# Sending normalised rows to the experts: one staging buffer in place of three, one batch per step

**Trace summary.** How to read it: one execution, slowest core, us unless ns; L and a number is a source line. 1 busy time by engine, 2 the same in 40 slices (tenths; PEclk the granted TensorE clock), 3 DMA queues, 4 the chain that set the end, 5 groups by cost and what they waited for, 6 DMA issues and landing times. The chain is left out here.

```text
span 533.6 us, 10870 instructions
## 1 busy us (share of the span) xinstructions
PE 410.4 (77%) x2626; PEld 355.1 (67%) x2627; DVE 278.9 (52%) x1084; ACT 218.3 (41%) x500; POOL 253.6 (48%) x292
## 2 busy tenths in 40 slices
PE   2878999998887979798719925788888888877762
PEld 2756778776676768676508824677777777766652
DVE  1526666665566666556608748443343344424552
ACT  0246676654454555444314231244443444432210
POOL 1436775445556575566630730044454444453343
PEclk9989999999798999979658967998898899879886
DMA  7963342223224333322341213044334444228884
GB/s 200 236 200 119 103 136 66 63 79 107 72 90 124 96 88 101 91 62 85 115 142 49 88 53 80 20 121 135 113 113 132 118 123 121 80 66 211 242 223 121
DMA packets 48006, 61.17 MB, mean 115 GB/s; under 512 B 6782, under 2 KB 38849, under 8 KB 47842
## 3 DMA queue, kind: packets, MB, share of 16 engines
q1 hardware_dynamic: 40338, 45.24, 31.4%
q0 software_dynamic: 6144, 14.75, 8.4%
q10 hardware_dynamic: 1488, 0.75, 0.5%
HBM read 34.37 MB, written 20.51 MB: 103 GB/s over the span
## 5 line engine op out<-in xcount | busy, mean ns | idle before, releaser
L1048 POOL DMA_INDIRECT expert_rows<-returned,row_to x64 | 62.5, 976 | 100.7 <-ACT returned L1116 62.6
L462 POOL TENSOR_SCALAR ctx_norm<-ctx_raw,rstd,minus_mean_rstd 125x192 f32<-125x192 f32 x96 | 47.3, 505 | 57.1 <-issue 22.2
L96 POOL DMA_INDIRECT token_rows<-send,send_rows x56 | 55.9, 999 | 35.2 <-DVE send_rows L236 20.1
L456 POOL TENSOR_TENSOR rstd<-var_eps,minus_half 128x5 f32<-128x5 f32 x39 | 46.3, 1187 | 42.2 <-DVE var_eps L530 41.3
L740 PE MATMUL s_ps<-ctx_norm_t,q_t 97*112 97x375 f32 x128 | 50.5, 520 | 2.2 <-ACT probs L645 1.2
L622 ACT ACTIVATE ctx_norm_t<-x2t_ps 97x750 f32<-97x750 f32 x32 | 25.5, 797 | 48.3 <-PE x2t_ps L750 37.6
L792 PE MATMUL ct_ps<-probs_t,ctx_norm 125*97 125x112 f32 x384 | 42.8, 261 | 0.0
L1432 PE MATMUL g_ps<-gate_up_hi,tile_t_hi 128*128 x128 | 41.2, 322 | 1.3 <-DVE tile_t_lo L1195 1.3
L792 PEld LDWEIGHTS ct_ps<-probs_t,ctx_norm 125*97 125x97 f32 x384 | 39.6, 166 | 0.1
L1195 DVE TENSOR_TENSOR tile_t_lo<-d_ps,tile_t_hi 128x512 fp32r<-128x512 f32 x32 | 22.1, 692 | 33.3 <-ACT tile_t_hi L1098 23.1
L1432 PE MATMUL g_ps<-gate_up_hi,tile_t_lo 128*128 x128 | 38.3, 299 | 0.0
(11 more groups left out here) (204 smaller groups left out, 1157.1 us busy)
## 6 DMA issues: line engine op xcount, KB each, us to landing
ctx_raw<-in_ctx_in SPq DMA_DIRECT2D x32, 281.2 KB
returned<-token_rows SPq DMA_DIRECT2D x64, 129.0 KB
returned<-expert_rows SPq DMA_DIRECT2D x16, 448.0 KB, 6.6
out<-x_sb SPq DMA_DIRECT2D x8, 448.0 KB, 3.4
x_sb<-in_x SPq DMA_DIRECT2D x1, 3136.0 KB, 26.3
x_norm_all<-x_norm SPq DMA_DIRECT2D x28, 112.0 KB
send<-x_norm_all SPq DMA_DIRECT2D x28, 112.0 KB
stage<-in_gate_up_t SPq DMA_DIRECT2D x8, 320.0 KB, 3.4
```

Source lines behind the costliest of these rows:

```text
L96: nc.gpsimd.indirect_dma_start(token_rows, bass.IndirectOffsetOnAxis(ap=slots[:, j, k:k + 1], axis=0), rows[0:T, j, :], None, bounds_check ...
L456: nc.gpsimd.tensor_tensor(RS[:, j, :], VE[:, j, :], HALF[:, :], ALU.pow).then_inc(rstd_ready, 1)
L462: nc.gpsimd.tensor_scalar(X2N[:, (i + 3) % 4, t, 0:DC], RAW[:, (i + 3) % 4, t, :], RS[0:KP, j, t:t + 1], NM[0:KP, j, t:t + 1], ALU.mult, A ...
L1048: nc.gpsimd.indirect_dma_start(expert_rows, bass.IndirectOffsetOnAxis(ap=DEST[:, p % 4, k:k + 1], axis=0), YO[:, p % 2, k, :], None, bound ...
```

**Timings so far.**

| what | value |
|---|---|
| median of 3 runs | 503.64 us (501.54 to 503.99) |
| span of the profiled execution, first to last instruction | 533.6 us |
| its mean granted TensorE clock | 0.894 |
| busy: TensorE, VectorE, ScalarE, GpSimd | 410.4, 278.9, 218.3, 253.6 us |
| first load of the second block | 276.98 us into the span |

**Reference program.**

```python
x = x + cross_attention(layernorm(x), ctx)          # layer norms, q k v, softmax over 375 rows, output matrix
xn = layernorm(x)
scores = sigmoid(xn @ gate_w.T + lb_bias)           # 8 experts
topw, topi = top_k(scores, 2)
for e in range(8):                                  # each token counts for its 2 experts
    sel = (topi == e).any(-1)
    wmean = mean of the normalised weights of the tokens that chose e
    out += where(sel, mlp_e(xn) * wmean, 0)
x = x + out + shared_mlp(xn)                        # mlp: silu(x gate) * (x up), then down
```

**Patch.** The buffers XN and XNA and the four slots go. A tile SEND holds the rows of batches 0 to 23, SEND_LAST those of 24 to 31, and ScalarE writes each normalised row there at once, from where TensorE transposes it and the indirect DMA reads it. SLOT holds the target rows of all 32 batches, so nothing is overwritten while a send is under way. SP's two copies per batch are gone, with their semaphores. GpSimd sends batch i - 14 in step i, and at the end of the first block waits until the 24 batches have landed. The loop of three turns is written out, so that all 44 steps are straight-line code on each engine. The diff, cut to its core:

```diff
-        SEND = sb("send", [128, GROUP, SW])
+        SEND_LAST = sb("send_last", [128, 2 * GROUP, SW])
...
-        SLOT = sb("send_rows", [T, GROUP, 2], I32)
-        SEND_LAST = sb("send_last", [128, GROUP, SW])
-        SLOT_LAST = sb("send_rows_last", [T, GROUP, 2], I32)
+        SLOT = sb("send_rows", [T, B, 2], I32)
...
+        def row(b):
+            return (SEND, b) if b < B - 2 * GROUP else (SEND_LAST, b - (B - 2 * GROUP))
+
+        def send(b):
+            rows, at = row(b)
             for k in range(2):
-                nc.gpsimd.indirect_dma_start(token_rows, bass.IndirectOffsetOnAxis(ap=slots[:, j, k:k + 1], axis=0),
-                                             rows[0:T, j, :], None, bounds_check=E * R - 1, oob_is_err=False)\
-                    .then_inc(sent[j], 16)
+                nc.gpsimd.indirect_dma_start(token_rows, bass.IndirectOffsetOnAxis(ap=SLOT[:, b, k:k + 1], axis=0),
+                                             rows[0:T, at, :], None, bounds_check=E * R - 1, oob_is_err=False)\
+                    .then_inc(sent, 16)
...
-            for j in range(GROUP):
-                if slots is SLOT:
-                    need(dve, sent[j], 32 * s, r, 10 ** 6, 32)
-            nc.vector.tensor_copy(slots[:, :, 0], CMAX[:, :]).then_inc(slot_ready, 1)
...
+            nc.vector.tensor_copy(SLOT[:, blk, 0], CMAX[:, :]).then_inc(slot_ready, 1)
...
-            XN = s1("x2_norm", [T, 2, D])
             XNS = s1("xn_t", [128, DT, BLOCK])
-            XNA = s1("x2_norm_all", [T, B - GROUP, D])
+            SEND = s1("send", [128, B - 2 * GROUP, SW])
...
             def steps(eng, step, first=-5):
-                for i in range(first, LEAD):
-                    step(i, 0)
-                with eng.Fori(0, TURNS) as r:
-                    for i in range(LEAD, LEAD + GROUP):
-                        step(i, r)
-                for i in range(LEAD + GROUP * TURNS, LAST):
+                for i in range(first, LAST):
                     step(i, 0)
...
-                    if valid(i - 3):
-                        b = i - 3
-                        need(sp, xn_ready, b + 1, r, B)
-                        last_ones = isinstance(r, int) and b >= B - GROUP
-                        sp.dma_start(SEND_LAST[0:T, b % 4, 0:D] if last_ones else XNA[:, b + GROUP * r, :],
-                                     XN[:, b % 2, :]).then_inc(xna_full[b % 2], 16)
-                    if valid(i - 11):
-                        b = i - 11
-                        need(sp, xna_full[b % 2], 16 * (b // 2 + 1), r, 16 * B // 2, 32, apart=True)
-                        if b < GROUP and isinstance(r, int):
-                            sp.wait_ge(zeroed, 16 * E)
-                        need(sp, sent[b % 4], 32 * (b // 4), r, 10 ** 6, 32)
-                        sp.dma_start(SEND[0:T, b % 4, 0:D], XNA[:, b + GROUP * r, :]).then_inc(send_full[b % 4], 16)
...
-                    for first, js in ((14, (0, 1)), (15, (2,)), (16, (3,))):
-                        s = (i - first) // 4
-                        if i % 4 == first % 4 and 0 <= s < NB - 2:
-                            for j in js:
-                                need(pool, slot_ready, 4 * (s + 1), r, 4 * NB, 4, apart=True)
-                                need(pool, send_full[j], 16 * (s + 1), r, 16 * NB, 16, apart=True)
-                                send(j, SEND, SLOT)
+                    if 0 <= i - 14 < B - 2 * GROUP:
+                        b = i - 14
+                        need(pool, slot_ready, 4 * (b // GROUP + 1), r, 4 * NB, 4)
+                        need(pool, xn_ready, b + 1, r, B)
+                        send(b)
 
                 steps(pool, step)
+                pool.wait_ge(sent, 32 * (B - 2 * GROUP))
...
                         need(act, nm_ready, i + 5, r, 10 ** 6)
-                        need(act, xnt_done, b - 1, r, B)
-                        need(act, xna_full[b % 2], 16 * (b // 2), r, 16 * B // 2, 32)
-                        nc.scalar.activation(XN[:, b % 2, :], X[:, b + GROUP * r, :], ACT.Identity,
+                        if b == B - 1:
+                            act.wait_ge(zeroed, 16 * E)
+                        rows, at = row(b)
+                        nc.scalar.activation(rows[0:T, at, 0:D], X[:, b + GROUP * r, :], ACT.Identity,
...
+                        rows, at = row(b)
                         for kt in range(DT):
                             last = nc.tensor.transpose(tr_ps[:, kt * T:(kt + 1) * T],
-                                                       XN[:, b % 2, kt * 128:(kt + 1) * 128], ID[0:T, 0:T])
+                                                       rows[0:T, at, kt * 128:(kt + 1) * 128], ID[0:T, 0:T])
...
-                for j in range(GROUP):
-                    sp.wait_ge(sent[j], 32 * NB)
+                sp.wait_ge(sent, 32 * B)
...
-                pool.wait_ge(slot_ready, 4 * (NB - 1))
-                for j in range(GROUP):
-                    send(j, SEND, SLOT)
-                pool.wait_ge(slot_ready, 4 * NB)
-                for j in range(GROUP):
-                    send(j, SEND_LAST, SLOT_LAST)
+                for s in (NB - 2, NB - 1):
+                    pool.wait_ge(slot_ready, 4 * (s + 1))
+                    for b in range(GROUP * s, GROUP * (s + 1)):
+                        send(b)
```

More of the change, by code:

```diff
@@ L80, in attention_and_experts @@
         BEFORE = sb("before", [128, E, E])
-        SEND = sb("send", [128, GROUP, SW])
+        SEND_LAST = sb("send_last", [128, 2 * GROUP, SW])
         TOKEN = sb("token_ids_sb", [T, B])
-        SLOT = sb("send_rows", [T, GROUP, 2], I32)
-        SEND_LAST = sb("send_last", [128, GROUP, SW])
-        SLOT_LAST = sb("send_rows_last", [T, GROUP, 2], I32)
+        SLOT = sb("send_rows", [T, B, 2], I32)
         ONES = sb("ones", [T, 128])
-        send_full = [sem(f"send_full{j}") for j in range(GROUP)]
-        sent = [sem(f"sent{j}") for j in range(GROUP)]
+        sent = sem("sent")
         slot_ready = sem("slot_ready")
         down_full = sem("down_full")
-        def send(j, rows, slots):
+        def row(b):
+            return (SEND, b) if b < B - 2 * GROUP else (SEND_LAST, b - (B - 2 * GROUP))
+        def send(b):
+            rows, at = row(b)
             for k in range(2):
-                nc.gpsimd.indirect_dma_start(token_rows, bass.IndirectOffsetOnAxis(ap=slots[:, j, k:k + 1], axis=0),
-                                             rows[0:T, j, :], None, bounds_check=E * R - 1, oob_is_err=False)\
-                    .then_inc(sent[j], 16)
+                nc.gpsimd.indirect_dma_start(token_rows, bass.IndirectOffsetOnAxis(ap=SLOT[:, b, k:k + 1], axis=0),
+                                             rows[0:T, at, :], None, bounds_check=E * R - 1, oob_is_err=False)\
+                    .then_inc(sent, 16)
         ONESB = sb("ones_bf", [T, T], BF16)
@@ L205, in route, with place @@
                 .then_inc(route_ready, 1)
-        def place(dve, s, r, ps, rows, slots):
+        def place(dve, s, r, ps):
             need(dve, off_done, s + 2, r, NB + 1, 1)
@@ L229, in place @@
                 dve.wait_ge(zeroed, 16 * E)
-            for j in range(GROUP):
-                if slots is SLOT:
-                    need(dve, sent[j], 32 * s, r, 10 ** 6, 32)
-            nc.vector.tensor_copy(slots[:, :, 0], CMAX[:, :]).then_inc(slot_ready, 1)
-            nc.vector.tensor_copy(rows[0:T, :, D], TOKEN[:, blk]).then_inc(slot_ready, 1)
-            nc.vector.tensor_copy(rows[0:T, :, D + 1], CMAX[:, :]).then_inc(slot_ready, 1)
-            nc.vector.tensor_tensor(slots[:, :, 1], CSUM[:, :], CMAX[:, :], ALU.subtract)\
+            nc.vector.tensor_copy(SLOT[:, blk, 0], CMAX[:, :]).then_inc(slot_ready, 1)
+            rows, at = row(GROUP * s)
+            nc.vector.tensor_copy(rows[0:T, at:at + GROUP, D], TOKEN[:, blk]).then_inc(slot_ready, 1)
+            nc.vector.tensor_copy(rows[0:T, at:at + GROUP, D + 1], CMAX[:, :]).then_inc(slot_ready, 1)
+            nc.vector.tensor_tensor(SLOT[:, blk, 1], CSUM[:, :], CMAX[:, :], ALU.subtract)\
                 .then_inc(slot_ready, 1)
@@ L355, in attention_and_experts @@
             xnt_ready = sem("xnt_ready")
-            xna_full = [sem(f"xna_full{j}") for j in range(2)]
             base_ready = sem("base_ready")
@@ L433, in _ @@
                 nc.gpsimd.memset(BEFORE[:, :, :], 1.0).then_inc(cleared, 1)
[L435 to L436 removed]
+                nc.gpsimd.memset(SEND_LAST[:, 2 * GROUP - 1, 0:D], 0.0).then_inc(cleared, 1)
+                nc.gpsimd.memset(SEND_LAST[:, 2 * GROUP - 1, D:SW], NOWHERE).then_inc(cleared, 1)
                 nc.gpsimd.memset(P[:, 0, 0:T], 1.0).then_inc(cleared, 1)
@@ L1242, in _ @@
                 block_step(0)
-                place(dve, NB - 2, 0, COUNTS, SEND, SLOT)
+                place(dve, NB - 2, 0, COUNTS)
                 route(dve, NB - 1, 0)
@@ L1248, in _ @@
                 block_step(1)
-                place(dve, NB - 1, 0, COUNTS, SEND_LAST, SLOT_LAST)
```

(1 more changed line is left out.)

9 lines of the change are left out of this document (2 added, 7 removed).

**Forecast.** Bound: TensorE in the attention stage, idled by a power late behind GpSimd's four sends, its clock then falling. 7.4 + 8.3 - 1.0 + 2.3 = 17.0 us of 533.6, 3.2%; applied to 503.64: 487.5 us, range 480 to 498.

**Outcome.** Change in run time: -3.1%.

The changed kernel takes **486.59 us** (median of 4 runs, 484.91 to 489.76), the kernel before on the same chip 503.33 us (4 runs, 501.54 to 503.99). The ratio is 0.9685, with a 95% interval of 0.9635 to 0.9736, so the gain is 16.7 us (13.3 to 18.4). The forecast was 487.5.

The account below looks back on a forecast made before the run.

Parts of the forecast that it names:

- (a): Attention stage, group's first step: two sends instead of four let the power start earlier and shrink TensorE's hole, 7.4 us gained.
- (c): Group's last step, which had no send, gets two: later power shifts VectorE's chain, 1.0 us charged.
- (b): Four attention stretches with sends: TensorE's clock no longer falls behind the shorter hole, 8.3 us gained, the upper bound.
- (f): Attention stage's tail: last eight sends come 1.8 us earlier and SP's last copy of 0.53 us goes, 2.3 us gained.
- (d): SP's queue: removing the copies of rows gains nothing, since they are hidden.
- (e): Attention stage: writing the loop out brings no further gain or loss.
- the clock still falls: Rival: the hole left in TensorE is long enough that (b) gives nothing, 495.4 us; chance 0.24.
- The stall is smaller without the profiler: Rival: sends are cheaper in unprofiled runs, gain about 4.5 us, so 499; shares chance 0.11 with the hidden stall.
- Copies and sends hidden: Rival: TensorE does not really wait for the power, only the tail changes, 501 us; shares 0.11 with the small stall.
- GpSimd becomes the pace: Rival: sends in every step, stretched beside VectorE to double cost, make GpSimd limit the attention stage, 522 us; chance 0.05.
- what would show it: Signs: x_norm waits 6 us or less, powers within 1.2 us, stretches 26 to 27.5 us, clock 0.98, load near 260.

Follow-up runs that it names:

- kernel with 12 dummies: Changed kernel with the old order of sends (4-2-2-0) and 12 dummy matmuls in TensorE's hole: 499.41 us, ratio 0.9933.
- two kernels with dummies: Changed kernel with the old order of sends and 20 or 12 dummy matmuls in TensorE's hole: 499.89 and 499.41 us.
- even-step kernel: Changed kernel with all sends in even steps, one batch before and one behind the context write: 491.46 us, ratio 0.9789.
- second profile of the kernel before: The kernel before, unchanged, profiled once more: 499.26 us, with a profiled span of 497.5 us.
- slowed kernel: Changed kernel with one unused addition on GpSimd behind each step's sends: 540.74 us, ratio 1.0755.

**Why the prediction was right.**

The time was right within 0.9 us, and the mechanism was the one told: the late power, the hole, the clock. Four terms of the sum were mis-sized: (a) and (c) gave too little gain, (b) and (f) too much.

- **(a), 7.4 us predicted, 9.7 measured.** From the kernel with 12 dummies to the changed one the group shrinks by 2.6 us at the same clock, the four stretches by 9.7. The failed step is "what is late next is ScalarE's exponential", taken to stay where it was. It moved too: it began 2.36 us after the last variance before (194.09 after 191.73) and begins 1.97 after it now (186.07 after 184.10), in part because an operation of VectorE's routing ahead of it is shorter (0.41 us at 191.80, 0.17 at 184.16). x_norm thus comes 2.35 us earlier and not 1.86, and 0.70 us of the hole are left, not 1.4. The stretch without sends has the same hole of 0.70 us (at 106.30), so nothing of what the sends added to it is left.
- **(b), 8.3 us predicted, 5.1 measured.** The busy time fell by 8.2 us, as worked out; the step that failed is to take all of it as gain ("I take the whole 8.3"). The two kernels with dummies show the clock at 1.00 and only 1.3 us per group; TensorE spends what it saves standing for the logits. That the clock would stay up after a short hole was right: its mean is 1.00 in all four stretches.
- **(c), 1.0 us charged, nothing measured.** The power of the last step is 0.9 us later, as said, and the even-step kernel shows that it costs nothing.
- **(a) to (c) together** were put at 14.7 us, and the four stretches show 15.1, or 13.9 against the second profile of the kernel before. That the sum came out right is in part luck, since the errors of (a), (b) and (c) cancel.
- **(d) and (e), nothing predicted and nothing measured.** The copies put back leave the first load where it was, and the written-out loop has a ratio of 1.0007.
- **(f), 2.3 us predicted, 0.8 measured.** The sends at the end did move: from the power that opens the tail to the end of the last send it is 26.90 us (228.76 to 255.66), before 29.49 (243.25 to 272.74), 2.6 us gained where 1.8 were predicted. The failed step is "nothing but the end of the stage is queued behind that wait, and the copy's 0.53 us is gone". The end of the stage is what counts, and behind GpSimd's own wait it comes 1.8 us later (6.08 us for 4.25 when that wait alone moves). By what path within the 6.06 us is not shown.

The sum was 17.0 us; the trace shows 15.9 (15.1 and 0.8), the runs 16.7. Applying 3.2% to the median made 16.1 of it. The repeated profile shows that this scaling was not needed, since the 30 us lay in the other block; it moved the forecast by 0.9 us.

Of the rivals, "the clock still falls" is out by the clock of 1.00. "The stall is smaller without the profiler" is out: the 30 us were in the second block. "Copies and sends hidden" is half right, for the copies. "GpSimd becomes the pace" did not come about. Its point of decision, sends of about 2.0 us, stays untested: the slowed kernel loses 10.6 us per group with GpSimd busy 70% of the time (26.25 of 37.53 us), but in it VectorE is held up too.

Two readings under that rival were off. The send at 263.01 does not lie beside an idle VectorE but beside two of its routing operations (263.17 and 263.51), and VectorE's work covers only the first 0.16 us of the one at 193.75. In the changed kernel's attention stage most sends take 0.94 to 1.02 us. Once a group one lies beside two operations of the routing's ranking and takes 1.04 to 1.10 (189.18: 1.09), and one takes 1.17 (128.16). The Trainium skill (SBUF — State Buffer, Who interferes with whom) states that VectorE in a two-port mode contends with GpSimd, and that whichever issues first keeps the other out for its whole instruction. The slowed kernel agrees in part: VectorE's row of 2.60 us ends with GpSimd's addition, but it starts 0.66 us ahead of it (166.62 and 167.28), and no row shows the mode of an instruction. That a send, too, can get longer beside VectorE is seen in the second block, on its twelfth send in the two profiles of the kernel before. In the first VectorE is idle beside it:

```profile
307.21 0.95 POOL L96 DMA_INDIRECT token_rows<-send_last,send_rows_last  x1 [0.30 <-issue]
```

in the second it lies beside three elementwise operations of VectorE of 0.68 to 0.69 us (305.15, 305.87 and 306.48):

```profile
304.80 1.85 POOL L96 DMA_INDIRECT token_rows<-send_last,send_rows_last  x1 [0.30 <-issue]
```

So sends can stretch as the rival has it; in the attention stage none was longer than 1.17 us.

Of "what would show it", the waits for x_norm came to 7.9 us and not to 6 or less: 4.4 of them, the longest 1.9, lie in the first 70 us, ahead of all sends, and the kernel before has them too; in the four stretches each is 0.70. The powers start within 1.2 us of their input, but for one of 1.5 (225.09). A clock over 0.98 and two sends behind each context write came as told, and the first load of the next stage came at 261.72 for "near 260". Of the four stretches two lie between 26 and 27.5 us; the first took 28.20, the last, which holds a little less work, 25.11.

**What to carry to other kernels.**

A burst of DMAs that one engine issues delays whatever small instruction stands behind it on that engine (here 2.8 us behind four sends). Spread them, and look in the timeline for the instruction that the burst makes late, not at the engine's busy share. When you slow one engine to see what it is worth, read the other engines' rows too: the added operation may hold them up. When TensorE stalls and its clock falls, price the stall and the clock apart: saved busy time is gain only up to the next wait, which has to be looked for in the same step. After a stall is gone, read the waits again: the next two, the tail's sends and the logits behind the routing, were together worth nearly as much (8.1 and 7.4 us between medians) as the change itself.

**What was not expected of the hardware.**

- A hole of 0.70 us leaves the granted clock at 1.00 (scores 1.43 us), one of 2.78 us in the same place brings it down (scores 2.71 us, for 3.26 us and 1.91); dummy matmuls of 64 columns in the hole keep it up.
- At the end of a block, an engine's own wait for its indirect DMAs is dearer than another engine's wait for the same DMAs: 6.06 to 6.18 us from the last send to the next load in the eight profiles in which GpSimd waits for 24 batches, 4.24 to 4.25 in the four in which SP does. In two more, with only 20 batches to wait for, other work ends the stage, and it is 6.91.
- Beside an addition of 1.90 us on GpSimd an operation of VectorE that else takes 0.17 us took 2.60 (at 166.62 in the slowed kernel), and a send that takes 0.95 us with VectorE idle took 1.85 beside three of its operations.
- One profiled execution had its second block 34 us longer than the next one of the same kernel (256.6 and 222.7 us), while its first block agreed to 2.2 us.
